# Late shared up blocks behind the last pair, with a new order of constants, first norms, weight loads and register reads

**Profiler page.** One profiled execution on the slowest core, in us unless ns is written; L12 is line 12 of the kernel. 1 busy time (PEld: TensorE's weight loads), 2 busy tenths in 40 slices (PEclk: granted clock), 3 DMA queues, 4 the chain that ended last, 5 costly groups with the idle time before them and its releaser, 6 DMA issues.

```text
span 127.9 us, 2474 instructions
## 1 busy us (share of the span) xinstructions
PE 104.5 (82%) x615; PEld 82.1 (64%) x615; DVE 77.4 (61%) x255; ACT 47.5 (37%) x117; POOL 65.8 (51%) x90
## 2 busy tenths in 40 slices
PE   0199879999999999999983999999999999990000
PEld 0194547987999764546642898988788788880000
DVE  1652547666856879866703476677888842489500
ACT  4049654665444247643721366662222300000000
POOL 7837785017954200003787877167748483066750
PEclk9999999999999999999998699999999999999855
DMA  2804998725699990000387565746745222794230
GB/s 65 272 0 118 326 303 294 288 72 193 186 299 354 384 369 28 0 5 3 119 233 202 168 199 157 238 171 228 261 169 205 82 85 82 259 338 187 83 122 0
DMA packets 13901, 22.87 MB, mean 179 GB/s; under 512 B 2096, under 2 KB 8640, under 8 KB 13888
## 3 DMA queue, kind: packets, MB, share of 16 engines
q1 hardware_dynamic: 10528, 12.22, 27.7%
q0 software_dynamic: 3360, 10.49, 25.9%
HBM read 11.56 MB, written 4.19 MB: 123 GB/s over the span
## 4 chain that ended last, share of the span: by engine, by line
PE 63%; DVE 11%; issue 10%; POOL 9%; POOLq 1%; ACT 1%; DVEq 0%
PE H L579 12%; PE Y L587 12%; PE M L538 10%; PE Y L492 8%; PE H L481 6%; PE H L508 6%; PE T L444 5%; POOL X L351 3%; POOL out L394 2%; DVE X L1118 2%; POOLq L40 1%; PE M L502 1%; POOL lane L302 1%; PE T L431 1%; POOL rstd L344 1%
## 5 line engine op out<-in xcount | busy, mean ns | idle before, releaser
L372 POOL DMA_INDIRECT XS<-table,source x16 | 16.2, 1012 | 20.6 <-issue 20.6
L389 POOL DMA_INDIRECT routed<-Y,dest x16 | 15.8, 988 | 10.6 <-POOLq L385 5.1
L579 PE MATMUL H<-XST,W 128*128 (+1 forms) x124 | 20.2, 287 | 0.3 <-issue 0.3
L587 PE MATMUL Y<-WD,AT 128*128 (+1 forms) x62 | 20.1, 407 | 0.2 <-DVE AT L1021 0.2
L579 PEld LDWEIGHTS H<-XST,W 128*128 128x128 f32 x124 | 17.2, 199 | 3.0 <-issue 1.8
L1028 DVE SCALAR_TENSOR_TENSOR Y<-Y,mask 128x256 f32 (+1 forms) x31 | 15.0, 483 | 4.1 <-issue 1.5
L508 PE MATMUL H<-XT,su 128*128 128x512 f32 x32 | 14.6, 600 | 0.0
L538 PE MATMUL M<-sd,GS 128*128 128x256 f32 x64 | 14.2, 381 | 0.0
L717 ACT ACTIVATE R<-H 128x128 f32<-128x128 f32 x31 | 8.6, 277 | 13.5 <-PE H L579 11.2
L538 PEld LDWEIGHTS M<-sd,GS 128*128 128x128 f32 x64 | 12.1, 190 | 2.3 <-issue 0.7
L1021 DVE TENSOR_TENSOR AT<-R 128x128 f32<-128x128 f32 x31 | 9.1, 294 | 6.5 <-ACT R L717 6.3
(11 more groups left out here) (163 smaller groups left out, 155.2 us busy)
## 6 DMA issues: line engine op xcount, KB each, us to landing
W<-WU SPq DMA_DIRECT2D x31, 128.0 KB
W<-WT SPq DMA_DIRECT2D x11, 256.0 KB, 4.1
WU<-in_L_ffn_w_up POOLq DMA_DIRECT2D x1, 2048.0 KB, 11.4
WD<-in_L_ffn_w_down POOLq DMA_DIRECT2D x1, 2048.0 KB, 14.9
XS<-routed SPq DMA_DIRECT2D x8, 256.0 KB, 5.1
ctx_raw<-in_ctx SPq DMA_DIRECT2D x2, 512.0 KB, 4.0
table<-XN SPq DMA_DIRECT2D x8, 128.0 KB, 7.3
su<-in_L_ffn_shared_up SPq DMA_DIRECT2D x1, 512.0 KB, 4.1
```

What stands on the lines that cost most here:

```text
L372: pool.indirect_dma_start(XS[:, r, :], None, table, bass.IndirectOffsetOnAxis(ap=source[:, r:r + 1], axis=0), bounds_check=TOKENS - 1, oob ...
L389: pool.indirect_dma_start(routed, bass.IndirectOffsetOnAxis(ap=dest[:, r:r + 1], axis=0), Y[:, r * D:(r + 1) * D], None, bounds_check=ROWS ...
L579: last = pe.matmul(H[use % 2][:, 0:P], W2[:, n % NW2, kb * F2:(kb + 1) * F2], XST[:, bass.ds(n * D - e * D + kb * P, P)], start=(kb == 0), ...
L587: pe.matmul(YB[use % 2][:, 0:D], AT[:, n % 2, :], WD[:, bass.ds(e * D, D)], start=True, stop=True).then_inc(y_ready, 1)
```

**Timings so far.**

| What | before |
|---|---|
| median of 3 runs | 131.13 us (130.03 to 131.27) |
| the profiled execution: its own time / its span | 129.67 us / 127.9 us |
| mean granted TensorE clock | 0.957 |
| busy: PE / DVE / POOL / ACT | 104.5 / 77.4 / 65.8 / 47.5 us |
| chain that ended last: PE / DVE / issue / POOL | 63% / 11% / 10% / 9% |

**Reference program.**

```python
def _L0_xattn_ref(h, token_ids, Wg, Wu, Wd):          # Wg = Wu = Wd = ctx, 4 x 256 x 256
    expert_ids = minimum(clip(token_ids, 0, 12499) // 3125, 3)
    for e in range(4):
        y = einsum(silu(h @ Wg[e].T) * (h @ Wu[e].T), Wd[e])
        out = where(expert_ids == e, y, out)

def _L0_ffn_ref(h, router_weight, e_bias, w_up, w_down, shared_up, shared_down):
    scores = sigmoid(h @ router_weight.T)             # 16 experts in 4 groups
    # top 2 groups by their two best biased scores, then the top 2 experts in them
    routed = sum over the 2 chosen of weight * relu2(h @ w_up[e]) @ w_down[e]
    return routed + relu2(h @ shared_up) @ shared_down

x = x + _L0_xattn_ref(_layernorm(x), itok, ctx, ctx, ctx)
x = x + _L0_ffn_ref(_layernorm(x), ...)
```

**Modification.**

- GpSimd builds the identity matrix before other constants, and TensorE's weight transposes wait for it alone.
- The weight load of pair 0 waits only for the first saved weight (pair 0 is always expert 0); the others wait each for their own number of saved weights.
- The first layer's norms are in groups of 1, 1, 1, 2 and 3 tiles instead of 1, 2, 3 and 2, with the roots of four groups between GpSimd's gathers, and a new order of the stages on TensorE, ScalarE and VectorE. Fewer filler matmuls (`WARM_UP`, `KEEP_WARM`, `BRIDGE`).
- Shared up blocks 6 and 7 go behind the last pair, ahead of down tiles 1 to 7; block 5 goes behind `invert_rows`. The uses of the H banks are renumbered.
- In the second layer TensorE and VectorE read the register of one pair in each pair (4 and 10 ahead) instead of all at once; the numbers for GpSimd's waits are worked out during the first pairs.
- At the end four down tiles, not five, are added before the first output tile; 4, 5, 6 and 7 are added behind output tiles 0, 1, 3 and 5.

```diff
-LN1_GROUPS = [(0, 1), (1, 3), (3, 6), (6, NT)]
-ROOT_BEFORE = {3: 0, 6: 1}
+LN1_GROUPS = [(0, 1), (1, 2), (2, 3), (3, 5), (5, NT)]
+ROOT_BEFORE = {3: 0, 4: 1, 5: 2, 7: 3}
-SD_EARLY = 1
-ADD_BEHIND = {0: 5, 1: 6, 3: 7}
+SD_EARLY, SU_EARLY = 1, 6
+ADD_BEHIND = {0: 4, 1: 5, 3: 6, 5: 7}
-WARM_UP, KEEP_WARM, BRIDGE = 17, 5, 6
+WARM_UP, KEEP_WARM, BRIDGE = 13, 4, 4
+PE_AHEAD, DVE_AHEAD = 4, 10
...
-        H_SLOTS = NP1 + CHUNKS * SB
+        H_SLOTS = NP1 + SU_EARLY
+        H_SHARED_LATE = H_SLOTS + NP2 - SU_EARLY
... SyncE
+            sp.wait_ge(w_saved, 1)
+            sp.dma_start(W1[:, 0, :], WT[:, 0:KB * F1]).then_inc(w1_in[0], 16)
             sp.wait_ge(pairs1_ready, 1)
-            e = pair_experts(mybir.EngineType.SP, e_reg1, 0, NW1, NT - 1, E1 - 1)
-            sp.wait_ge(w_saved, E1)
-            for n in range(NP1):
+            e = [0] + pair_experts(mybir.EngineType.SP, e_reg1, 1, NW1, NT - 1, E1 - 1)
+            for n in range(1, NP1):
+                if n < E1:
+                    sp.wait_ge(w_saved, n + 1)
... GpSimd: the identity first, then minus_half, tile_end, pair_no, pair_slot, then the rest
+            const(pool.memset(ident[:], 0.0))
             count(lane[:], [[1, P], [0, NT]])
             assert n[0] == CONSTS_PLACE
-            const(pool.memset(ident[:], 0.0))
...
-            root(2)
-            root(3)
+            root(4)
... TensorE
             def transpose_w(e):
-                pe.wait_ge(consts, CONSTS)
+                pe.wait_ge(consts, CONSTS_IDENT)
...
             transpose_x1(0)
             hidden(0, e[0])
+            transpose_x1(1)
             warm_up(KEEP_WARM)
-            transpose_x1(1)
+            hidden(1, e[1])
+            project(0)
             transpose_x1(2)
-            project(0)
-            hidden(1, e[1])
+            project(1)
             hidden(2, e[2])
...
             rank_rows()
             shared_up_block(4)
-            shared_up_block(5)
             invert_rows()
-            shared_up_block(6)
-            shared_up_block(7)
+            for m in range(5, SU_EARLY):
+                shared_up_block(m)
             pe.wait_ge(wd_in, 16)
             pe.wait_ge(pairs2_ready, 1)
-            e = pair_experts(mybir.EngineType.PE, e_reg2, 0, 4, NR - 1, E2 - 1)
+            e = pair_experts(mybir.EngineType.PE, e_reg2, 0, PE_AHEAD, NR - 1, E2 - 1)
...
             for n in range(NP2 + 1):
                 if n < NP2:
                     slot_up(n, e[n])
-                if n == 0:
-                    e += pair_experts(mybir.EngineType.PE, e_reg2, 4, NP2, NR - 1, E2 - 1)
+                if PE_AHEAD + n < NP2:
+                    e += pair_experts(mybir.EngineType.PE, e_reg2, PE_AHEAD + n, PE_AHEAD + n + 1, NR - 1, E2 - 1)
...
+            for m in range(SU_EARLY, CHUNKS * SB):
+                shared_up_block(m)
             for t in range(SD_EARLY, NT):
                 shared_down_tile(t)
... ScalarE
-            for m in range(2 * SB):
+            for m in range(SU_EARLY):
                 shared_act(m)
... (behind the last slot_relu)
+            for m in range(SU_EARLY, CHUNKS * SB):
+                shared_act(m)
... VectorE
-            e = pair_experts(mybir.EngineType.DVE, e_reg2, 0, NP2, NR - 1, E2 - 1)
-            steps_of_tiles()
+            e = pair_experts(mybir.EngineType.DVE, e_reg2, 0, DVE_AHEAD, NR - 1, E2 - 1)
...
+                if DVE_AHEAD + n < NP2:
+                    e += pair_experts(mybir.EngineType.DVE, e_reg2, DVE_AHEAD + n, DVE_AHEAD + n + 1, NR - 1, E2 - 1)
+                steps_step(n - 1)
                 weigh_step(n - NR)
-            for t in range(SD_EARLY, 5):
+            for t in range(SD_EARLY, 4):
                 add_shared(t)
```

More of the change, by code:

```diff
@@ L322, in _ @@
             count(token_no[:], [[1, NT]], channel=NT)
+            const(pool.memset(ident[:], 0.0))
             count(lane[:], [[1, P], [0, NT]])
             assert n[0] == CONSTS_PLACE
-            const(pool.memset(ident[:], 0.0))
-            const(pool.memset(same_token[:], 1.0))
-            const(pool.memset(tie_bound[:], -TINY))
             pool.wait_ge(consts, n[0])
@@ L330, in _ @@
                                      pattern=[[-1, P]], channel_multiplier=1))
-            const(pool.memset(same_token[:, :, 0], 0.0))
-            const(pool.affine_select(out=tie_bound[:], in_=tie_bound[:], compare_op=ALU.is_gt, fill=0.0,
-                                     base=0, pattern=[[1, GROUPS], [-1, GROUPS]], channel_multiplier=0))
+            assert n[0] == CONSTS_IDENT
             const(pool.memset(minus_half[:], -0.5))
@@ L337, in _ @@
             count(pair_slot[:], [[P, NP2]], channel=1)
+            const(pool.memset(same_token[:], 1.0))
+            const(pool.memset(tie_bound[:], -TINY))
+            pool.wait_ge(consts, n[0])
+            const(pool.memset(same_token[:, :, 0], 0.0))
+            const(pool.affine_select(out=tie_bound[:], in_=tie_bound[:], compare_op=ALU.is_gt, fill=0.0,
+                                     base=0, pattern=[[1, GROUPS], [-1, GROUPS]], channel_multiplier=0))
             count(slot_no[:], [[0, K2], [P, NT]], channel=1)
@@ L504, in route, with shared_use @@
                 last.then_inc(logits_ready, 1)
+            def shared_use(m):
+                return (H_SHARED if m < SU_EARLY else H_SHARED_LATE) + m
             def shared_up_part(m, kb):
                 c, ib = divmod(m, SB)
-                return pe.matmul(H[(H_SHARED + m) % 2][:], su[:, kb, ib * P:(ib + 1) * P],
+                return pe.matmul(H[shared_use(m) % 2][:], su[:, kb, ib * P:(ib + 1) * P],
                                  XT2[:, kb, c * CW:(c + 1) * CW], start=(kb == 0), stop=(kb == KB - 1))
             def shared_up_begun(m):
-                c, use = m // SB, H_SHARED + m
+                c, use = m // SB, shared_use(m)
                 pe.wait_ge(su_in, 16)
@@ L600, in _ @@
             hidden(0, e[0])
+            transpose_x1(1)
             warm_up(KEEP_WARM)
-            transpose_x1(1)
+            hidden(1, e[1])
+            project(0)
             transpose_x1(2)
-            project(0)
-            hidden(1, e[1])
+            project(1)
             hidden(2, e[2])
-            project(1)
             transpose_x1(3)
-            project(2)
             transpose_x1(4)
             hidden(3, e[3])
+            project(2)
+            hidden(4, e[4])
             transpose_x1(5)
-            hidden(4, e[4])
             project(3)
@@ L616, in _ @@
             transpose_x1(6)
+            project(4)
             transpose_x1(7)
-            project(4)
             for n in range(6, NP1):
@@ L702, in shared_act @@
             def shared_act(m):
-                use = H_SHARED + m
+                use = (H_SHARED if m < SU_EARLY else H_SHARED_LATE) + m
                 act.wait_ge(h_ready, use + 1)
@@ L728, in _ @@
             gate(0)
-            apply_norm(1, 2)
             save_xt1(1)
+            gate(1)
             save_xt1(2)
-            gate(1)
+            apply_norm(1, 4)
+            save_xt1(3)
             gate(2)
-            apply_norm(2, 4)
-            save_xt1(3)
-            apply_norm(2, 5)
             save_xt1(4)
             gate(3)
+            apply_norm(2, 7)
+            gate(4)
             save_xt1(5)
-            gate(4)
-            apply_norm(3, 7)
+            save_xt1(6)
             gate(5)
-            save_xt1(6)
             save_xt1(7)
@@ L835, in pair_masks, with steps_step @@
                 dve.sem_inc(ready, 1)
[L837 to L841, removed]
+            def steps_step(i):
+                if i == 0:
+                    then(V.tensor_reduce(later[:], passed2[:].rearrange("p e t -> p t e"), AXX, ALU.add))
+                if i == 1:
+                    settle()
+                    then(V.scalar_tensor_tensor(out=row_steps[:], in0=later[:], scalar=-1.0,
+                                                in1=pair_no[:, 0:NR - 1], op0=ALU.mult, op1=ALU.add))
+                if i == 2:
+                    settle()
+                    V.tensor_scalar(steps_reg[:], row_steps[:], float(Y_SLOTS + E2), None, ALU.add
+                                    ).then_inc(steps_ready, 1)
             def norm_stats(t):
@@ L1038, in _, with group_stats @@
             e = pair_experts(mybir.EngineType.DVE, e_reg1, 0, NP1, NT - 1, E1 - 1)
[L1039 to L1045, removed]
+            def group_stats(group):
+                t0, t1 = LN1_GROUPS[group]
+                for t in range(t0, t1):
+                    dve.wait_ge(x_in[t], 16)
+                    norm_stats(t)
@@ new lines, in group_var @@
+            def group_var(group):
+                norm_means(*LN1_GROUPS[group])
+                norm_var(group)
+            for g in range(2):
+                group_stats(g)
+                group_var(g)
+                norm_root(g)
+                apply_norm(g)
+            group_stats(2)
+            group_var(2)
+            gate(0)
+            norm_root(2)
```

(24 more changed lines are left out.)

**After the run.** The edit cost 1.7% of the run time.

The changed kernel takes 132.44 us (median of 4 runs, 131.66 to 134.0); beside it the kernel before takes 130.7 us. The ratio is 1.0174, 95% interval 1.011 to 1.0239: slower, where about 4 us less was forecast. All ratios leave out executions in a slower state of the chip (here the one of 134.0 us), so they are not quotients of the medians.

What follows compares the result with a forecast made beforehand. Four limits in turn: short steps at the start, TensorE to the routing, gathers and TensorE in first pairs, final stores. Gains of 2.0 + 1.0 + 2.5, less 0.9, then late up blocks, put the first store 4.1 us sooner: 127.0 us (124.6 to 129.7).

Steps and rivals of the forecast that it cites:

- spread over the pairs: Second layer's pairs: TensorE's read of 27 numbers, a 2.45 us hole at 66.83, is spread out, helping pairs end sooner.
- The rival that the prediction named: Pairs: a register read costs 0.5 us or more; VectorE's period becomes 1.45 us, kernel about 132.5 us; chance of slower 0.07.
- Two up blocks leave the middle: Ahead of the pairs: two shared up blocks, 3.53 us in the chain, leave this stretch, so the pairs start sooner.
- The rank inversion: Middle, before the gathers: with one up block ahead instead of two, the first gather issues about 1.0 us sooner.
- The bound by the gathers: Middle: last gather lands about 82.6, its tile was transposed at 85.04, so only 2.5 us of slack can be gained.
- The end: After the pairs: up blocks add 3.5 us of TensorE, yet the first store comes at 108.7, 4.1 us sooner.
- The front: Start to routing: earlier identity about 1 us, tile 1's own root about 1 us more; 2.0 us taken.

**Why the prediction was wrong.**

**Main cause.** The kernel is slower since TensorE now reads its expert numbers one at a time inside the pairs of the second layer. The step that failed: the prediction had TensorE's read of 27 numbers "spread over the pairs". It counted the removed hole of 2.45 us as a gain and gave the 27 single reads no price on TensorE (it priced only VectorE's, at 0.13 us each). Measured from the first to the last weight load of a down projection, the pairs take 36.3 us instead of 32.0. The 32.0 us still hold some 1.0 us of slow clock behind the hole. From the second load to the last, where the clock was full but for the first half us, it is 35.1 instead of 29.95 us: 5.1 us for the 24 reads that fall there, about 0.2 us each. The block had cost 2.45 us of hole and 1.0 us of slow clock, 3.4 us for 27 reads, 0.13 each. Put alone into the kernel before, the single reads took it from 130.49 to 132.38 us (ratio 1.0184, that of the whole change is 1.0174). Taken alone out of the changed kernel, with the 27 numbers read in one block again, they left 131.02 us (ratio 1.0069). So they make up half of the changed kernel's loss or somewhat more (1.0 of 2.0 us by the spans); without them its other parts, which were to gain some 4 us, gain nothing.

**How a read costs so much.** In TensorE's order the read stands between the up projection of a pair and the down projection of the one before it. The matmuls ahead of it last 0.45 us; then, in the later pairs, the weight load of the down projection comes 0.17 to 0.33 us late with nothing in the profile that it waited for, and the loads are back to back where the reads stop. In the Trainium skill, "Perfetto Trace Analysis", section "Tensor Engine Instruction (MATMUL, LD_WEIGHTS)", the sequencer pushes a matmul into a queue and is then ready for the next instruction. It would fit with that that a read is partly hidden behind the queued matmuls; no run shows it. The Trainium skill's page "DMA: Bandwidth & Descriptors", section "Latency and other measured facts", gives a `tensor_load` a floor of about 600 ns. Whether the register reads here are of that kind no run shows. No run here times a single read by itself. If one begins with the matmuls ahead of it, the 0.45 us and the 0.17 to 0.33 us of idle make 0.6 to 0.8 us, an estimate. Four reads at once stand in 0.68 us, between the arrival of the numbers (60.74) and the first matmul of down tile 0 (61.42). By these two a single read would cost about what four cost together; groups of a few inside the pairs were not tried.

**The rival that the prediction named.** It said that the kernel ends slower, near 132.5 us, if VectorE's single reads cost 0.5 us or more. The time came out there (132.44 us), but by another engine, so the number was luck: with all of VectorE's numbers read at once and TensorE's still one by one, the kernel took 132.73 us, and the pairs 36.6 us.

**Two up blocks leave the middle.** The prediction took 3.5 us from ahead of the pairs, limited only by the gathers. TensorE gained little of it. Pair 0 starts 1.16 us sooner: down tile 0 ahead of it starts 0.73 us sooner (61.42 for 62.15), and the filler matmuls behind that tile are four instead of six, 1.03 us instead of 1.46. The rank inversion did come 1.0 us sooner, as forecast, but TensorE now sits idle for 1.57 us ahead of down tile 0, for VectorE's expert numbers are there only at 60.74 and four of them have then to be read. The blocks had filled that wait. Put back, they delayed pair 0 by 1.38 us, so 2.1 of their 3.5 us had been free. The bound by the gathers was never reached: the last gather was issued at 78.33, and its tile was transposed at 83.35.

**The end.** The prediction had the pairs end 4.6 us sooner; they ended 0.45 us later. From there its sum holds: 3.43 us of up blocks (3.5 forecast), then three down tiles, then VectorE. With the last load at 102.98, where it was, it gives 102.98 + 3.97 + 5.2 + 1.5 = 113.7 us for the first store, with 3.97 us from the last down projection load to the first late down tile; measured 114.55, as GpSimd starts a store some 0.8 us after VectorE is done. Late up blocks stand ahead of the down tiles that the first stores wait for, so one would expect them to turn into time as soon as the pairs do not end sooner. But with both up blocks put back ahead of the pairs the kernel took 131.34 us and the last store was only 0.7 us sooner, and with TensorE's reads in one block as well their place made no difference (131.10 us with the blocks ahead of the pairs, 131.02 behind them).

**The front.** Forecast 2.0 us, measured -0.17 us where the experts are chosen. Both steps that were named happened (transposes 0.93 us sooner, tile 1 normalised 3.75 us sooner). What was left out is the last tile: four roots stand between the gathers, the last gather is issued 1.03 us later than before, and three tiles share its norm, so that tile 5 is transposed 0.90 us later than before (26.02 for 25.12). With one root moved behind it the last gather was issued 1.49 us sooner, but its data landed only 0.24 us sooner, and the experts were chosen 0.38 us sooner. Another grouping, with tile 5 out of the last group, was not tried; which of the two holds up the front more stays open.

**What to carry to other kernels.**

A block of register reads that shows as one hole in an engine's time is not removed by spreading it: here each single read cost more than its share of the block, even with the slow clock behind the hole counted in, and inside a loop where the engine has no slack every one of them is paid. A wait that the profile puts down to another engine is worth checking against the semaphores in the code. Before work is moved out of a stage, look at what the engine would wait for next; filler in front of a wait is worth only the part that is longer than the wait. And a head start at the first tiles counts only if the last tile has it too.

**What the runs showed of the hardware.**

- Single register reads on TensorE, each between matmuls, cost about 0.2 us each in time lost (5.1 us over 24 of them; 4.6 us when the changed kernel is compared with itself with the reads in one block). One block of 27 left a hole of 2.45 us, 0.09 us each, or 0.13 with the slow clock behind it. VectorE's block of 31 took 3.97 us, 0.13 each. In the changed kernel VectorE's single reads, one each in 21 pairs, cost nothing that shows while TensorE sets the pace (132.73 us with them in one block).
- After the hole of 2.45 us TensorE's granted clock fell to 0.50 of full speed, the lower of its two levels: it was 0.50 from 70 to 72 us and on average 0.75 from 72 to 73, then 1.00, and one pair took 2.08 us instead of 1.10. After a hole of 2.15 us in the kernel with the reads in one block and the up blocks ahead of the pairs it was 0.50 from 71 to 74 us, and two pairs took over 1.9 us. In the changed kernel, without the hole, the clock was 1.00 from 70 to 83 us, where the kernel before had 0.90 on average. That gave back some 1.0 us, and the single reads cost 5.1 us.
- A gather of one tile issued 1.49 us sooner landed only 0.24 us sooner (4.36 us instead of 3.10 us from issue to landing).
